# Linear attention and experts: order of the state scan, grain of the norm signals, routing in three parts

**Profile.** One profiled execution on the slowest core, in us unless ns is written; L12 is line 12 of the kernel. 1 busy time (PEld: TensorE's weight loads), 2 busy tenths in 40 slices (PEclk: granted clock), 3 DMA queues, 4 the chain that ended last, 5 costly groups with the idle time before them and its releaser, 6 DMA issues. The chain is left out here.

```text
span 2778.1 us, 46184 instructions
## 1 busy us (share of the span) xinstructions
PE 2467.1 (89%) x15736; PEld 2142.5 (77%) x15736; DVE 1944.1 (70%) x4694; ACT 1290.9 (46%) x2873; POOL 329.6 (12%) x301
## 2 busy tenths in 40 slices
PE   5999999999999999999986989847888888759997
PEld 3898989989899898998975777744666666548886
DVE  4777777777777777777767666645777776358997
ACT  2555555555555555555543323224454444235552
POOL 4700000000000000000002222221222222110000
PEclk7999999999999999999997999977999999879999
DMA  4412112111111111111102011020100000021111
GB/s 138 138 47 76 46 46 77 46 70 53 46 70 53 70 53 46 70 53 63 46 30 78 26 49 38 28 97 11 40 29 29 29 29 18 18 93 33 50 35 42
DMA packets 82861, 146.68 MB, mean 53 GB/s; under 512 B 6288, under 2 KB 60064, under 8 KB 82096
## 3 DMA queue, kind: packets, MB, share of 16 engines
q1 hardware_dynamic: 80176, 136.76, 13.9%
q0 software_dynamic: 2560, 8.39, 1.0%
HBM read 61.15 MB, written 16.88 MB: 28 GB/s over the span
## 5 line engine op out<-in xcount | busy, mean ns | idle before, releaser
L595 ACT ACTIVATE att_probs<-att_probs,att_neg_top 128x128 f32<-128x128 f32 (+3 forms) x512 | 283.7, 555 | 299.1 <-DVE att_neg_top L685 295.9
L685 DVE CUSTOM_DVE_ANT_0 att_probs<-att_work,keep_causal 128x128 f32<-128x128 f32 (+3 forms) x512 | 229.4, 489 | 110.2 <-PE att_work L66 80.9
L64 PE MATMUL att_proj<-att_hTh,att_staged 128*128 128x512 f32 x512 | 201.3, 393 | 8.4 <-DVE att_hTl L71 6.4
L71 DVE TENSOR_TENSOR att_probs_tl<-att_work,att_probs_th 128x384 fp32r<-128x384 f32 (+1 forms) x384 | 206.1, 592 | 0.8 <-ACT att_probs_th L607 0.8
L66 PE MATMUL att_proj<-att_hTh,att_staged 128*128 128x512 f32 x512 | 201.9, 394 | 0.0
L65 PE MATMUL att_proj<-att_hTl,att_staged 128*128 128x512 f32 x512 | 201.5, 393 | 0.0
L575 ACT ACTIVATE att_qkTh<-att_proj 128x512 fp32r<-128x512 f32 x256 | 148.5, 587 | 87.6 <-PE att_proj L66 87.6
L486 PE MATMUL att_work<-keep_ident,att_probs 128*128 128x128 f32 x1280 | 164.7, 276 | 22.0 <-DVE att_probs L693 22.0
L607 ACT ACTIVATE att_probs_th<-att_work 128x384 fp32r<-128x384 f32 (+1 forms) x384 | 174.1, 534 | 15.0 <-PE att_work L486 15.0
L71 DVE TENSOR_TENSOR att_qkTl<-att_proj,att_qkTh 128x512 fp32r<-128x512 f32 x256 | 165.0, 683 | 19.7 <-ACT att_qkTh L575 19.7
L64 PE MATMUL att_work<-att_qkTh 128*128 128x128 f32 (+3 forms) x512 | 165.4, 323 | 13.8 <-DVE att_qkTl L71 11.8
(11 more groups left out here) (350 smaller groups left out, 7289.3 us busy)
## 6 DMA issues: line engine op xcount, KB each, us to landing
att_staged<-att_w_qk SPq DMA_DIRECT2D x128, 512.0 KB, 2.9
att_x_in<-in_x_dram SPq DMA_DIRECT2D x8, 512.0 KB, 5.3
att_raw<-in_wqk_dram POOLq DMA_DIRECT2D x16, 256.0 KB, 3.3
att_x_res<-in_x_dram SPq DMA_DIRECT2D x8, 512.0 KB, 4.7
x<-att_raw SPq DMA_DIRECT2D x8, 512.0 KB, 3.2
moe_x<-x SPq DMA_DIRECT2D x8, 512.0 KB, 5.0
moe_residual<-x SPq DMA_DIRECT2D x8, 512.0 KB, 4.6
x<-moe_y SPq DMA_DIRECT2D x8, 512.0 KB, 3.3
```

The costliest lines, as they stand in the source:

```text
L64: nc.tensor.matmul(out, still[0], moving[0], start=start, stop=False, **kw)
L71: return nc.vector.tensor_tensor(out, whole, high.bitcast(F32), ALU.subtract)
L595: nc.scalar.activation(row, row, ACT.Exp, bias=neg_top[:, i:i + 1], scale=-1.0, accum_out=total[:, i:i + 1]).then_inc(exp_done.sem, 1)
L685: nc.vector.tensor_tensor_reduce(out=probs[:, off[i]:off[i + 1]], in0=work[:, bank, col:col + n], in1=keep["causal"][:, S - n:S], scale=-s ...
```

**Old kernel.**

- median of 3 runs: 2773.34 us (2771.97 to 2773.5)
- the profiled execution's own time, its span: 2779.75 us, 2778.1 us
- TensorE matmuls busy in the span: 2467.1 us (89%)
- VectorE, ScalarE, GpSimd busy: 1944.1 us (70%), 1290.9 us (46%), 329.6 us (12%)
- mean granted clock of TensorE: 0.951 of full speed
- experts, 1528 to 1597 us of the span: TensorE 64.28 of 69 us, VectorE 47.04, granted clock 0.98
- linear attention, 2084 to 2153 us: TensorE 61.16 of 69 us, VectorE 51.01, granted clock 0.98
- routing block of one batch on VectorE: 1603.64 us (L1193) to 1609.28 us (next gate product, L1266)

**Task.**

```python
# experts of layer 0 (E = 128 experts, K = 8 basis blocks of I = 128, TOPK = 4)
probs = softmax(xt @ w_router)
topk_p, topk_idx = top_k(probs, TOPK)
topk_w = topk_p / (sum(topk_p) + EPS)
gate = (xt @ w_gate).reshape(T, K, I); up = (xt @ w_up).reshape(T, K, I)
basis = silu(gate) * up
mixed = einsum('tek,tki->tei', mix[topk_idx], basis)
...
# layer 1: rmsnorm, gated linear attention in chunks of 64, rmsnorm, gated MLP
h = rmsnorm(x, norm1_w)
def step(S, inp):                      # over the chunks
    b = cumsum(gc); qe = qc * exp(b)
    A = (qe @ (kc * exp(-b)).T) * mask
    o = qe @ S + A @ vc
    S = exp(b_last) * S + (kc * exp(b_last - b)).T @ vc
...
h2 = rmsnorm(x, ffn_norm_w)
ffn = silu(h2 @ w_gate) * (h2 @ w_up) @ w_down
```

**Modification.** Experts: `route_weights` is cut into three functions. The first (normalising the probabilities, the largest eight) stays behind the first gate product of tile 2; the second (sum of the best four, removing them from a copy) goes to the head of tile 3; the third (subtract, scale) goes behind the weighing of tile 3. Linear attention: on VectorE the state scan, which stood in two pieces around the hidden product of unit 2, goes in one piece behind the hidden product of unit 3, and the second masking moves ahead of it. The signals between the transposes, the high halves and the low halves of the normed rows count each block of 128 features (KD = 2) instead of both together, and TensorE's first products wait for one block at a time.

```diff
--- before.py
+++ after.py
@@ -1187,7 +1187,7 @@
                 link(nc.vector.tensor_reduce(top_logit[:], route_ps[:].rearrange("p (t e) -> p t e", t=TILES), AX.X, ALU.max))
                 nc.vector.tensor_scalar(neg_top[:], top_logit[:], -1.0, None, ALU.mult).then_inc(neg_ready.sem, 1)
 
-            def route_weights(b, link):
+            def route_best(b, link):
 
                 dve.wait_ge(exp_done.sem, exp_done.after(b, 1))
                 link(nc.vector.reciprocal(total[:], total[:]))
@@ -1197,6 +1197,8 @@
                 for t in range(TILES):
                     ins = nc.vector.max(best[:, t, :], probs[:, t, 0:experts])
                 link(ins)
+
+            def route_total(link):
                 nc.vector.memset(best[:, :, top:8], -1.0)
                 link(nc.vector.tensor_reduce(best_sum[:], best[:, :, 0:top], AX.X, ALU.add), wait_apart)
 
@@ -1205,6 +1207,8 @@
                 link(ins)
                 link(nc.vector.tensor_scalar(best_sum[:], best_sum[:], 1e-8, None, ALU.add))
                 link(nc.vector.reciprocal(best_sum[:], best_sum[:]))
+
+            def route_weights(link):
                 link(nc.vector.tensor_tensor(rest[:], probs[:], rest[:], ALU.subtract))
                 for t in range(TILES):
                     ins = nc.vector.tensor_scalar(rest[:, t, :], rest[:, t, :], best_sum[:, t:t + 1], None, ALU.mult)
@@ -1258,6 +1262,8 @@
                         xin.halve(dve, b + 1, 1 - q)
                     if t == 2 and not last:
                         route_tops(b + 1, link)
+                    if t == 3 and not last:
+                        route_total(link)
 
                     dve.wait_ge(mixed_done.sem, mixed_done.before(n, 1, back=2))
                     for c in range(2):
@@ -1265,7 +1271,7 @@
                         dve.wait_ge(silu_done.sem, silu_done.after(n, c + 1))
                         nc.vector.tensor_tensor(base[:, s, at], silu[:, s, at], gu[:, c, 1, :], ALU.mult).then_inc(base_done.sem, 1)
                         if t == 2 and c == 0 and not last:
-                            route_weights(b + 1, link)
+                            route_best(b + 1, link)
                     if t == 0:
                         copy_coefficients(b, q)
                         dve.wait_ge(coeff_ready.sem, coeff_ready.after(b, 1))
@@ -1273,6 +1279,8 @@
                     grid = base[:, s].rearrange("p (k i) -> p k i", k=basis)
                     by = coeff[:, q, t, :].rearrange("p (k o) -> p k o", o=1).to_broadcast([P, basis, inner])
                     nc.vector.tensor_tensor(grid, grid, by, ALU.mult).then_inc(weighed.sem, 1)
+                    if t == 3 and not last:
+                        route_weights(link)
                     if t == 0 and not first:
                         mixed_low(b - 1)
                     if t == 1 and not first:
@@ -1305,7 +1313,9 @@
             w.split_low(dve, "router", "sh_down")
             link, _ = linker(0)
             route_tops(0, link)
-            route_weights(0, link)
+            route_best(0, link)
+            route_total(link)
+            route_weights(link)
             shared_hidden(0)
             in_batches(dve, body)
             mixed_low(B - 1)
@@ -1397,9 +1407,9 @@
                 self.h0_done = m.counted(n + "h0_done", 1)
                 self.sq1 = m.counted(n + "sq1", 1)
                 self.hn_done = m.counted(n + "hn_done", 1)
-                self.in_psum = m.counted(n + "in_psum", 3)
-                self.ht_high = m.counted(n + "ht_high", 2)
-                self.ht_ready = m.counted(n + "ht_ready", 2)
+                self.in_psum = m.counted(n + "in_psum", 3 * KD)
+                self.ht_high = m.counted(n + "ht_high", 2 * KD)
+                self.ht_ready = m.counted(n + "ht_ready", 2 * KD)
                 self.low_done = m.counted(n + "low_done", 1)
                 self.low_copied = m.counted(n + "low_copied", 1)
                 self.qk_done = m.counted(n + "qk_done", 1)
@@ -1569,24 +1579,24 @@
 
         @block.tensor
         def _(pe):
-            def turn(ln, src):
-
-                return transpose_rows(nc, ln.X, src, ident)
-
             def inputs(ln, i, ready, src=None):
                 pe.wait_ge(ready.sem, ready.done(i))
-                turn(ln, src or ln.t1).then_inc(ln.in_psum.sem, 1)
+                src = src or ln.t1
+                for k in range(KD):
+                    for t in range(TILES):
+                        mm = nc.tensor.transpose(ln.X[:, k, t * P:(t + 1) * P], src[:, t, k * P:(k + 1) * P], ident[:])
+                    mm.then_inc(ln.in_psum.sem, 1)
 
             def low_rank(ln, i):
-                pe.wait_ge(ln.ht_ready.sem, ln.ht_ready.after(i, 1))
                 pe.wait_ge(w.ready, w.count("gk_w1"))
                 for k in range(KD):
+                    pe.wait_ge(ln.ht_ready.sem, ln.ht_ready.after(i, k + 1))
                     mm = products(nc, ln.X[0:rank, 0, :], w.part("gk_w1", k * rank, (k + 1) * rank),
                                   (ln.hT[0][:, k, :], ln.hT[1][:, k, :]), k == 0, k == KD - 1)
                 mm.then_inc(ln.low_done.sem, 1)
 
             def queries_keys(ln, i):
-                pe.wait_ge(ln.ht_ready.sem, ln.ht_ready.after(i, 1))
+                pe.wait_ge(ln.ht_ready.sem, ln.ht_ready.after(i, KD))
                 pe.wait_ge(w.ready, w.count("g_k"))
 
                 pe.wait_ge(ln.sum_done.sem, ln.sum_done.before(i, 1))
@@ -1684,12 +1694,13 @@
 
             def gate_up(ln, i, c):
                 if c == 0:
-                    pe.wait_ge(ln.ht_ready.sem, ln.ht_ready.done(i))
                     pe.wait_ge(w.ready_by_pool, w.count("g_up"))
                 else:
                     pe.wait_ge(ln.f_done.sem, ln.f_done.after(i, c))
                 for g, name in enumerate(("g_gate", "g_up")):
                     for k in range(KD):
+                        if c == 0 and g == 0:
+                            pe.wait_ge(ln.ht_ready.sem, ln.ht_ready.after(i, KD + k + 1))
                         col = k * inner + c * P
                         mm = products(nc, ln.X[:, g, :], w.part(name, col, col + P),
                                       (ln.hT[0][:, k, :], ln.hT[1][:, k, :]), k == 0, k == KD - 1)
@@ -1773,11 +1784,9 @@
                 ins.then_inc(done.sem, 1)
 
             def high_half(ln, i, n):
-
-                act.wait_ge(ln.in_psum.sem, ln.in_psum.after(i, n))
                 for k in range(KD):
-                    ins = nc.scalar.activation(ln.hT[0][:, k, :], ln.X[:, k, :], ACT.Copy, scale=norm_cols[:, n // 2, k:k + 1])
-                ins.then_inc(ln.ht_high.sem, 1)
+                    act.wait_ge(ln.in_psum.sem, ln.in_psum.after(i, (n - 1) * KD + k + 1))
+                    nc.scalar.activation(ln.hT[0][:, k, :], ln.X[:, k, :], ACT.Copy, scale=norm_cols[:, n // 2, k:k + 1]).then_inc(ln.ht_high.sem, 1)
 
             def copy_low(ln, i):
                 act.wait_ge(ln.low_done.sem, ln.low_done.done(i))
@@ -1837,7 +1846,7 @@
                     nc.scalar.activation(ln.t2[:, w * 512:(w + 1) * 512], ln.Y[:, w, :], ACT.Square).then_inc(ln.sq2.sem, 1)
 
             def out_high(ln, i):
-                act.wait_ge(ln.in_psum.sem, ln.in_psum.after(i, 2))
+                act.wait_ge(ln.in_psum.sem, ln.in_psum.after(i, 2 * KD))
                 nc.scalar.activation(ln.hT[0][:], ln.X[:], ACT.Copy).then_inc(ln.ot_high.sem, 1)
 
             def activate(ln, i, c):
@@ -1941,11 +1950,10 @@
                 rms1_root.solve(front_links[ln.q], slice(ln.q, ln.q + 1))
 
             def low_half(ln, i, n):
-                dve.wait_ge(ln.ht_high.sem, ln.ht_high.after(i, n))
                 for k in range(KD):
-                    ins = nc.vector.scalar_tensor_tensor(ln.hT[1][:, k, :], ln.X[:, k, :], norm_cols[:, n - 1, k:k + 1],
-                                                         ln.hT[0][:, k, :].bitcast(F32), ALU.mult, ALU.subtract)
-                ins.then_inc(ln.ht_ready.sem, 1)
+                    dve.wait_ge(ln.ht_high.sem, ln.ht_high.after(i, (n - 1) * KD + k + 1))
+                    nc.vector.scalar_tensor_tensor(ln.hT[1][:, k, :], ln.X[:, k, :], norm_cols[:, n - 1, k:k + 1],
+                                                   ln.hT[0][:, k, :].bitcast(F32), ALU.mult, ALU.subtract).then_inc(ln.ht_ready.sem, 1)
 
             def decay_minima(ln, i):
 
@@ -2046,7 +2054,7 @@
                     dve.wait_ge(ln.fl_done.sem, ln.fl_done.after(i, c - 1))
                 elif c == 0:
 
-                    dve.wait_ge(ln.ht_ready.sem, ln.ht_ready.after(i, 2))
+                    dve.wait_ge(ln.ht_ready.sem, ln.ht_ready.done(i))
                 at = slice((c % 2) * 512, (c % 2 + 1) * 512)
                 nc.vector.tensor_tensor(ln.t1[:].rearrange("p t d -> p (t d)")[:, at], ln.t2[:, at], ln.X[:, 1, :], ALU.mult).then_inc(ln.f_done.sem, 1)
 
@@ -2108,14 +2116,14 @@
                     hidden(*back, 1)
                 if now:
                     own_blocks(*now, 1)
```

(4 more changed lines are left out.)

**Predicted.** The prediction took TensorE to set the pace in both changed stages, with a few short waits for VectorE in each batch. Its terms, 20 + 12 - 2 + 9 + 6 = 45 us saved, gave 2728 us, range 2708 to 2752.

**Outcome.** New time over old: 0.9832, so faster.

| | before | after |
|---|---|---|
| median, runs | 2772.65 us, 4 runs | 2725.19 us, 4 runs (2721.51 to 2728.69) |
| ratio after / before | | 0.9832, 95% interval 0.9813 to 0.985 |
| profiled execution: time, span | 2779.75 us, 2778.1 us | 2721.51 us, 2719.9 us |
| span x (1 - granted clock), mean of runs | 134.7 us (the 19 runs beside the experiments) | 124.6 us (4 runs) |

The change takes 47.5 us off, 1.7%. The last row of the table is a measure of what the lower clock level costs; single executions scatter by about 5 us around it.

The account below looks back on a forecast made before the run.

Parts of the forecast that it names:

- Routing: Experts: with only the first routing part behind the gate product, TensorE's 2.9 us wait goes in seven batches; 20 us.
- State scan: Linear attention: scan moved ahead of unit 4 ends TensorE's wait at unit 2; 12 us, less 2 if gap short.
- Norm halves: Linear attention: halves of 0.7 us signalled apart let TensorE start about 1.3 us sooner in seven waits; 9 us.
- Clock: Linear attention: 1.2 GHz matmuls after unit 2's wait speed up, up to 1.7 us a batch, half counted; 6 us.
- strongest way to be slower: Linear attention: six scan links of 2.48 us overrun the gap by 11 us in seven batches; about 2810 us; slower 0.04.

**Why the prediction was right in its sum, and which steps missed.**

The prediction gave 2728 us, a sum of 45 us saved, and 2725.19 us was measured, 47.5 us less than before.

The main cause of the gain: three waits of TensorE for VectorE, each repeated in every batch, have nearly gone, because VectorE now does other work later or hands results over in smaller pieces. In the traces TensorE's wait for the gate product behind the routing block fell from 20.2 to 1.7 us, its wait for the low half of the second norm from 18.6 to 3.8 us, and its wait for hidden products from 14.7 to 3.0 us, 45.0 us together. Each part of the change alone gave its share by the medians: the routing 18.9 us, the norm signals 17.2 us, the scan 14.8 us, against 2776.05 us for the kernel before beside them. The three ratios multiplied (0.9929 x 0.9938 x 0.9953) give 0.982, within the interval of the whole (0.9813 to 0.985), so the parts neither help nor hinder each other by an amount that can be measured.

- Routing, predicted 20 us: right. The routing cut into three parts alone saved 18.9 us, with 18.5 us less waiting. The prediction said that the wait for the mixed rows would move along and not grow: 16.2 us before, 15.9 us after. The second part of the routing stands ahead of the next gate product and GpSimd does slow it, in one small instruction 0.53 instead of 0.17 us; 0.3 us of waiting is left in a batch, 1.7 us in all, where up to 1 us was allowed.
- State scan, predicted 12 us less 2: right in mechanism, and in size as far as the wait goes. The wait for hidden products fell by 11.7 us (10.8 us with the scan moved alone). What that is worth in time is less sure: with the scan moved alone the kernel took 14.8 us less by the medians (7 to 19 us), but in its trace the linear attention was only 6.7 us shorter, as TensorE was busy 8.1 us longer there, and 7.2 us of the gain lay in the experts, which that kernel does not change. A link of the scan takes 0.485 us in the median instead of 1.21 us, and the six of them 4.00 us, in a gap that the prediction put at 3.77 us; TensorE has no wait in front of the products behind it, and the 0.2 to 0.35 us that are left in a batch stand behind the hidden product of unit 0. That GpSimd made the scan slow, which the prediction read from one link of 2.48 us, was shown by a kernel that left the scan in place and cut GpSimd's row scaling to 8 of 256 features: three links fell from 5.14 to 2.39 us and the time by 13.2 us.
- Norm halves, predicted 9 us: mechanism right, size too small. The wait fell by 14.8 us in the whole change and by 14.5 us with the halves signalled apart and nothing else changed, where the time fell by 17.2 us (12 to 23 us) and the linear attention of the trace by 13.2 us. The first and the last batch have waits of their own, 2.9 and 2.8 us before and 0.9 and 0.8 us after, 4 us together, which lie outside the stretch from which seven waits were counted. In the seven others 12.9 us shrank to 2.1 us, 1.5 us each where 1.3 us was predicted: the 1.85 us became 0.7 us in three batches and nothing in four. In those four, transposes and chunk products just ahead ran at 1.2 GHz (granted clock 0.50), so there the wait was in part exchanged for slow matmuls.
- Clock, predicted 6 us: this step missed in its mechanism. It held that the matmuls behind the wait in front of unit 2 (0.67 us for the first, 0.63 us for the others) would become fast when that wait goes, in half of the batches. With the scan moved alone that wait was gone, yet the span times (1 - granted clock) stayed at 136.2 us against 134.7 us: the stretches at 1.2 GHz stood elsewhere, in four of seven batches behind the wait for the low half of the norm and in others ahead of it. With all parts together it fell to 124.6 us, 10 us less, and by the two traces more than half of it lay in the experts, where the prediction counted nothing: TensorE's busy time for the same matmuls fell by 6.3 us in the experts and by 4.9 us in the linear attention. In the experts three stretches at 1.2 GHz are left of seven; in the seven batches of the linear attention from which the waits were counted, four of seven. Cutting the routing alone already took 4.9 us off TensorE's busy time in the experts. What decides where such a stretch falls was not isolated.
- The prediction's strongest way to be slower, six links of 2.48 us each beside GpSimd: it did not come. Within the 4.00 us of the six links GpSimd has one subtraction of 1.33 us, and the six take 1.1 us more than six links of 0.485 us would.

So the sum came within 3 us in part by luck. The three waits fell by 45.0 us where its terms for them came to 39 us, mostly because the term for the halves was some 5 us too small, and the lower clock cost 10 us less where it counted 6 us for a reason that does not hold by itself. Together that is 55 us, more than the 47.5 us by which the medians differ; the waits come from two single executions, one 7 us above its median and one 4 us below.

**What to carry to other kernels.**

When an in-order engine feeds the engine that sets the pace, look at what stands directly ahead of each instruction that the fast engine waits for; cutting a block of side work at that point was worth its whole wait here (18.9 us for moving 3.4 us of VectorE work in seven batches). Before moving slow work, see what runs beside it: the scan was slow for what GpSimd did at that moment, and either moving it or taking GpSimd's work away shortened the wait by the same 10.8 us. A wait that is repeated in every batch has its own size in the first and the last; count those from the trace as well. And read a gain stage by stage: stages that an experiment did not change differed by up to 7 us between single traces, half of what one part of this change is worth.

**What the runs showed of the hardware.**

One 128x256 link of the scan (two inputs in SBUF) takes 0.48 us by itself, and one took 2.48 us while GpSimd worked on a 128x1024 tensor for 2.55 us. The Trainium skill, in "SBUF — State Buffer", section "SBUF: two separate sides", says that VectorE and GpSimd share a pair of ports as an exclusive lock for a whole instruction, and that an instruction of VectorE with two SBUF inputs needs it when the GpSimd instruction reads SBUF, as this one does. The trace agrees: the link of 2.48 us begins at 2096.79 us, just behind the start of GpSimd's instruction at 2096.43 us, and ends at 2099.27 us, 0.3 us after that instruction. A chain of links meets this again at each GpSimd instruction (5.14 us for three links beside the row scaling, 2.39 us without).

The slow stretch of TensorE is not tied to one wait. Executions of the same instructions put it at different places: in the trace of a kernel that moves only the scan and leaves the experts as they were, matmuls of 0.63 us in the experts stood ahead of the wait for the mixed rows instead of behind it. Its timeline:

```profile
1615.62 0.63 PE L66 MATMUL moe_gu<-moe_weightsh,moe_hTl 128*128 128x512 f32 x1
1616.79 0.33 PE L1069 MATMUL moe_mixed_ps<-keep_ident,moe_mixed 128*128 128x128 f32 x1 [0.55 <-POOL moe_mixed L1012]
```

In five batches that wait was then 0.55 us or less, or gone, instead of 1.8 us, and the stage 350.0 instead of 357.2 us long, although TensorE was busy for as long (317.9 against 318.0 us). In this trace slow matmuls ahead of the wait were in part hidden in it.
